# Issuing the products of probabilities and values for two steps together in an attention kernel

### Which function is being tuned?

```python
ct_q = x @ Wd_q_w + Wd_q_b
qt_c = heads(ct_q @ Wu_q_w + Wu_q_b)
qt_r = heads(_rope(ct_q @ Wq_r_w + Wq_r_b, cos, sin))
query = qt_c + qt_r
...
value = heads(ct_kv @ Wu_v_w + Wu_v_b)
attn = jnp.einsum('bhqd,bhkd->bhqk', query, key) / scale
attn = jax.nn.softmax(attn, axis=-1)
out = jnp.einsum('bhqk,bhkd->bhqd', attn, value)
...
x = _layernorm(x + attention)
x = _layernorm(x + mx_quantised_linear(x))
```

### What does the change do?

The probabilities get a fourth buffer. The value products, until now one at every step for the step two before, are issued at every odd step, for the steps three and two before.

```diff
-PROBS = 3
+PROBS = 4
...
                     if j == 0:
                         pe.wait_ge(k_part[2], NPART)
                         zero_product(PVB)
-                    if j >= 2:
+                    if j >= 3 and j % 2 == 1:
+                        product_v(j - 3)
                         product_v(j - 2)
```

### What did one profiled run look like?

How to read it: one execution, slowest core, us unless ns; L and a number is a source line. 1 busy time by engine, 2 the same in 40 slices (tenths; PEclk the granted TensorE clock), 3 DMA queues, 4 the chain that set the end, 5 groups by cost and what they waited for, 6 DMA issues and landing times.

```text
span 143.9 us, 3139 instructions; the slowest of 8 cores (142.7 to 143.9 us)
## 1 busy us (share of the span) xinstructions
PE 123.1 (85%) x1178; PEld 50.4 (35%) x1178; DVE 104.8 (73%) x191; ACT 89.7 (62%) x174; POOL 37.3 (26%) x121
## 2 busy tenths in 40 slices
PE   7968687899999999989799899899899989998040
PEld 2544233364535332333233233234233323363020
DVE  3146456797688669588989989988976886079953
ACT  4035567646793988599399499499499498700010
POOL 7200000060024006187862502502701721102000
PEclk9999999999999999999999999999999999999955
DMA  4983332247998300000002300000000000000001
GB/s 118 136 285 120 83 108 80 83 132 155 128 138 91 126 5 2 0 5 2 0 7 52 101 14 0 0 0 5 2 0 5 0 0 5 0 0 0 2 0 36
DMA packets 4244, 7.28 MB, mean 51 GB/s; under 512 B 722, under 2 KB 2914, under 8 KB 4134
## 3 DMA queue, kind: packets, MB, share of 16 engines
q1 hardware_dynamic: 4230, 7.09, 22.8%
HBM read 5.65 MB, written 1.43 MB: 49 GB/s over the span
## 4 chain that ended last, share of the span: by engine, by line
PE 45%; DVE 19%; ACT 17%; POOL 6%; issue 5%; DMA 5%; SPq 0%; POOLq 0%; DVEq 0%; ACTq 0%
ACT probs L729 11%; PE ps L573 10%; DVE pmax L810 9%; PE ps L556 7%; PE ps L525 6%; DMA x_sb<-xT 5%; PE ps L373 5%; PE ps L417 4%; PE ps L469 3%; ACT k_bf L694 3%; PE ps L476 2%; ACT KS L698 1%; POOL QS L1034 1%; ACT outT L734 1%; PE ps L389 1%
## 5 line engine op out<-in xcount | busy, mean ns | idle before, releaser
L810 DVE TENSOR_REDUCE pmax<-ps 128x2 f32<-128x1024 f32 x64 | 75.6, 1216 | 17.5 <-PE ps L525 17.5
L729 ACT ACTIVATE probs<-ps 128x512 f32<-128x512 f32 x128 | 68.4, 605 | 15.8 <-PE ps L556 15.4
L573 PE MATMUL ps<-probs,VS 128*9 128x256 f32 x512 | 39.5, 381 | 2.9 <-ACT outT L734 2.6
L525 PE MATMUL ps<-KS,QS 51*128 51x512 bf16 x128 | 35.2, 383 | 3.3 <-DVE pmax L810 2.3
L556 PE MATMUL ps<-QS,KS 51*128 51x256 bf16 x256 | 36.9, 273 | 0.4 <-POOL QS L1034 0.4
L556 PEld LDWEIGHTS ps<-QS,KS 51*128 51x128 bf16 x256 | 13.7, 94 | 30.7 <-issue 15.4
L373 PE MATMUL ps<-warm 128*128 128x512 bf16 x73 | 19.1, 404 | 1.0 <-DVE warm L777 1.0
L1020 POOL TENSOR_TENSOR mparts<-negm,zeros 128x4 bf16<-128x4 f32 x8 | 1.7, 213 | 66.5 <-DVE negm L817 66.5
L1034 POOL COPY QS<-mrows 3x64 bf16<-3x64 bf16 x64 | 14.8, 232 | 6.5 <-DVE mrows L824 3.3
L525 PEld LDWEIGHTS ps<-KS,QS 51*128 51x128 bf16 x128 | 10.3, 93 | 10.5 <-DVE pmax L810 4.7
L573 PEld LDWEIGHTS ps<-probs,VS 128*9 128x9 f32 x512 | 7.9, 88 | 17.0 <-ACT probs L729 10.4
(11 more groups left out here) (125 smaller groups left out, 93.3 us busy)
## 6 DMA issues: line engine op xcount, KB each, us to landing
k_parts<-k_bf SPq DMA_DIRECT2D x8, 120.0 KB
late_sb<-w_late SPq DMA_DIRECT2D x1, 579.5 KB, 11.4
KS<-k_parts SPq DMA_DIRECT2D x6, 96.0 KB
KS<-k_parts SPq DMA_DIRECT2D x2, 288.0 KB
x_sb<-xT SPq DMA_DIRECT2D x2, 256.0 KB, 7.2
x_sb<-xT SPq DMA_DIRECT2D x1, 512.0 KB, 9.5
tab_sb<-tables SPq DMA_DIRECT2D x1, 512.0 KB, 13.0
KS<-k_parts SPq DMA_DIRECT2D x2, 192.0 KB
```

The costliest lines, as they stand in the source:

```text
L525: return pe.matmul(bank(R0 + 2 * (t % 2) + g), QS[rows, unit, qt * P:(qt + 1) * P], KS[rows, unit, kc * CH:(kc + 1) * CH], start=True, sto ...
L573: mm = pe.matmul(ps[tile * QUAD:tile * QUAD + VW, PVB, 0:SQ], VS[:, 2 * pairs + half, 2 * unit + g, :], probs[:, j % PROBS, g, half * SQ:( ...
L729: act.activation(probs[:, j % PROBS, g, :], bank(b), ACT.Exp, scale=INV_TEMP).then_inc(ring_read, 1)
L810: dve.tensor_reduce(pmax[:, unit % 2, 2 * qt:2 * qt + 2, kc], ps[:, b:b + 2, :], AX.X, ALU.max).then_inc(r_used, 1)
```

### How fast was the old version?

| what | us |
| --- | --- |
| time, median of 3 (lowest, highest) | 146.51 (145.99, 146.95) |
| time of the profiled execution | 145.71 |
| its span on the slowest core (all: 142.7 to 143.9) | 143.9 |
| TensorE matmul busy | 123.1 (85%) |
| TensorE weight loads busy | 50.4 (35%) |
| VectorE busy | 104.8 (73%) |
| ScalarE busy | 89.7 (62%) |
| GpSimd busy | 37.3 (26%) |
| ScalarE, probabilities, 128 of 605 ns | 68.4 |
| TensorE, value products, 512 records in 64 steps | 39.5 |

### What was predicted before the run?

The prediction took TensorE as the bound early and a loop through several engines per head pair later. Early savings of 1.2 us, nothing from the five later loops or the last pair: 146.5 - 1.2 = 145.3 us, between 143.4 and 147.2 us.

### Did it help?

Run time went up by 2.4%.

The changed kernel takes 149.82 us (median of 4 runs, 149.68 to 149.91), the kernel before 146.25 us (median of 4, 145.92 to 146.95). The ratio is 1.0237, with a 95% interval from 1.0194 to 1.0279: slower by 2.4%, where a gain of 0.8% was forecast, and outside the range of 143.4 to 147.2 us. One execution of the last kernel of the experiments took 161.72 us, with the granted clock of one die down to 0.80 to 0.88, and is left out of that kernel's time and ratio as a slow run.

A forecast was written before the change was run, and what follows sets the result against it.

The forecast's parts named there:

- In the early stretch TensorE is the bound, and twelve pairs save 0.1 us each, 1.2 us: Early head pairs, TensorE busy 10.36 of 10.70 us: fewer switches save 0.1 to 0.2 us a pair, 1.2 us counted.
- The period of 1.13 us: Kernel before: time claimed from the score tiles after the value product at 82.99 to the next product.
- After the turn the block puts the next maxima tiles back by 0.4 us, but the last maximum starts within 0.1 us of where it did; five loops, nothing: Later head-pair loops of about 10.85 us: a block of about 1.0 us delays maxima tiles; net nothing, within 0.7 us.
- The gain set against it: Later loops: the value product no longer waits for the copy of the output bank, 0.34 us.
- The fourth buffer only keeps ScalarE as free as before: Whole kernel: the fourth buffer of probabilities leaves ScalarE as free as before; no time counted.
- The last pair is paced by ScalarE and stays: Last head pair: ScalarE sets its pace, so its time stays unchanged.
- The way to the other side that the prediction named: Every loop: 1.0 us blocks starve ScalarE's and VectorE's banks, 0.25 us or more each, 148.0 us; slower by over 1%: 0.17.

The follow-up runs named there:

- the last kernel of the experiments: The changed kernel with single products at the first two steps of each unit and the side work moved to even steps: 147.91 us, ratio 1.0139.

### Why was the prediction wrong?

The main cause: the two products together hold TensorE for 0.98 us at a time, and what TensorE feeds waits behind them: ScalarE's three banks, VectorE's two pairs, and the side work (values, rotations, sums of the outputs and the like) that stood in the same steps as the pairs. The kernel took 149.82 us against 146.25, ratio 1.0237, though its matmuls were busy 123.3 us against 123.1. The matmuls of the score tiles for the exponentials stood idle 9.8 us, 7.6 of it for a bank that ScalarE hadn't freed, where they had idled 0.4 us. Of the 3.6 us lost, 1.33 are in three early units and 1.28 in the last one, both with side work, and 1.02 in four middle units with one piece of it. With the side work moved by one step in both kernels the pairs cost the early units -0.39 us, the last one -0.07 and the middle ones 1.00 us, and the kernels took 147.56 us with pairs and 147.13 without. (A unit is two heads in eight steps; its turn is TensorE's wait for the unit's maximum ahead of its first step.)

**"In the early stretch TensorE is the bound, and twelve pairs save 0.1 us each, 1.2 us": this step failed.** The early three units became 1.33 us slower, not 1.2 faster. That TensorE was the bound there was read rightly: it was busy 20.66 us of 21.00 (40 to 61 us), and the chain of waits runs over TensorE alone from 34.83 to 46.90 and from 49.42 to 60.38. What failed is that it would stay so. In the changed kernel it was busy 19.63 of the same 21.00 us, and 12% of the chain there are VectorE's maxima, which had no part in it before. The saving for each pair was sized right: one product keeps the next score tile from loading for 0.55 us (82.99 to 83.54 in the kernel before), a pair for 0.98 (87.44 to 88.42), so 0.12 us less than two. (The period of 1.13 us was that of the product before; the one at 82.99 was followed by the next after 1.50 us, a wait for the output's copy included.) But the side work stood at odd steps, and the pairs were put at the same ones, which the prediction left out. With the side work moved to even steps the changed kernel's early units took 37.55 us and the kernel 147.56 us; the same move in the kernel before brought nothing (37.94 against 37.82 us, kernel 0.8% slower). So the early units lost by pair and side work in one step. Even with that mended the pairs gained them 0.39 us and not the 1.2 to 1.4 us of twelve savings.

**"After the turn the block puts the next maxima tiles back by 0.4 us, but the last maximum starts within 0.1 us of where it did; five loops, nothing": right in kind, mis-sized.** The second maximum of the stretch started 0.37 us later against the unit's first tile (3.08 us behind it, before 2.71). VectorE's wait of 0.23 us ahead of the third took most of that up. But the last maximum started 0.23 us later and not within 0.1: it waited for a tile behind the second block, which the first block had made late by way of the output's copy and ScalarE's banks, and the prediction looked at the first block alone. Four middle units lost 1.02 us, a term that had been put at nothing. With single products at the first two steps of each unit and pairs everywhere else, they went back to 43.95 us (43.80 before, 44.82 changed). The gain set against it didn't shorten the unit: the product's wait for the output's copy is gone from the trace, but the copy itself is on the chain of waits (0.32 us at 86.11), right behind the first block.

**"The fourth buffer only keeps ScalarE as free as before": right.** Alone it changed the time by 0.16%, and in the changed kernel 18.6 of the 18.7 us that ScalarE idled ahead of its exponentials ended with a score tile, not with a product that frees a buffer.

**"The last pair is paced by ScalarE and stays": this failed.** The last unit lost 1.28 us. ScalarE didn't pace it alone before: from 117.56 to 123.77 us the chain of waits runs over TensorE, with the sums of the outputs (0.86 us) and the other side work in it. With pairs TensorE waits for a bank in every second step, fills it, issues 0.98 us of products, and only then the sums and the next tiles. ScalarE then idles 1.23 us behind the second sums, where it had idled 0.65 (before, then after):

```profile
120.33 2.07 ACT L729 ACTIVATE probs<-ps 128x512 f32<-128x512 f32 x4 [0.65 <-PE ps L556]
```

```profile
124.04 2.06 ACT L730 ACTIVATE probs<-ps 128x512 f32<-128x512 f32 x4 [1.23 <-PE ps L556]
```

With the pair moved between the two banks of a step the last unit was back at 13.59 us (13.54 before), with the two products apart at 13.30.

**The way to the other side that the prediction named**, ScalarE's and VectorE's banks starved once in two steps, every loop longer by 0.25 us or more, 148.0 us, is right in kind: ScalarE did idle 0.38 us behind two of the blocks of a middle unit, and the unit's loop grew by 0.24 us. That the figures meet is partly luck, since in the middle units it wasn't a delay in every second step: with single products at a unit's first two steps and the other pairs left in, ScalarE's two waits of 0.38 us stayed, and all but 0.15 us of the four units' loss was gone. It was too low in sum, since it left the last unit and the side work out, and with 17% for slower it was held too unlikely. The starving itself can be worked out. When TensorE waits for a bank, the others are full. In the changed kernel ScalarE frees one at 87.07 us and has three exponentials left, which end at 88.54; TensorE has to put a tile, the block and the next tile behind that moment, and is ready at 88.92, 0.38 us too late. In the kernel before, too, four exponentials with full banks took 2.07 us, so three about 1.5, against an estimate of 1.0 us for the block and 0.4 us for each of the two tiles.

What also fell is the explanation that the place of the block decides everything. Moving the pair ahead of the wait cured the last unit, but made the kernel 5.3% slower, as VectorE then idled 0.67 us per two steps; moving both maxima tiles ahead of it as well left 3.0%, as ScalarE's loop then ran over the block again, with 2.67 us for two steps. With the two products apart, and as many switches as before, the kernel was at 148.24 us, 1.6 us below the block, and nearly all of that is the last unit's 1.52 us; the middle units regained 0.24 us and the early ones lost 0.34 us more. So for units with maxima no run shows length or place of the block alone as the cause.

On the order of work the Trainium skill ("PSUM — Partial Sum Buffer", section "Engine vs sequencer instructions") says that matmuls start and complete in program order, while a weight load can overlap matmuls in flight. The trace agrees: the score tile issued behind the block of 87.44 us starts at 88.42, right behind it, and its row has no wait for a bank.

What stays open: why the effects of single products at the turn and of the moved side work don't add (together 1.39% slower than before, within 0.78 and 1.99%, where the two gains would have left 0.3 to 0.5%), and why the early units stay at 39.49 us with the two products apart: steps of uneven work aren't excluded for the units with maxima.

### What carries over to other kernels?

Where one engine issues in order for several consumers, the grain of its work counts against what the shallowest consumer's buffers hold: write down what work the consumer still has when it frees the buffer that the feeder waits for (1.47 us here), and set against it the refill of that buffer, the block, and the work ahead of the next hand-over (1.85 us). A switch saved (0.12 us here) is worth having only while that sum stays below. Before batching by parity, look at what else already stands in the steps of that parity, and don't take it for granted that the engine that is the bound stays it: here TensorE had less to do in the early units and waited more.

### What did the runs show of the hardware?

Switching TensorE between score tiles (two row groups of 51 rows) and value products (four column groups) costs less than the idle times around it suggest. The weight loads idle 0.21 us ahead of a product and 0.43 us behind it (0.64 us for both switches), but a pair still takes 0.98 us against two singles of 0.55, so that only 0.12 us goes with two of the switches. The 0.43 us stay behind the pair as well: in the rows of the kernel before the matmuls of a product last 0.62 us, from 82.99 to 83.61, past the next tile's weight load at 83.54. The Trainium skill ("TensorEngine Tiling (Array Packing)", section "Key Properties") says that changing the tiling mode drains TensorE; that the pair saves something agrees with it, but these rows don't tell a drain from the rest of the idle time. With the two products apart, which has all the switches back, the kernel is still 1.6 us faster than with the block.
